# A three-stage decoder layer on 8 cores: the last item's work by halves, narrow TensorE fillers in the head, and a new order of steps

## The chip, the cores and the metric

One Trainium2 chip, 8 cores, one launch. Each core computes 4 of the 32 items (sequences) on its own; nothing passes between cores. The metric is the device time of the slowest core in microseconds: 67.94 us as the median of 3 runs (67.87 to 68.05) for the kernel before.

## The reference

```
x = x + attn(layernorm(x))        # adds its own input too: out_proj(...) + layernorm(x)
x = x + xattn(layernorm(x), ctx, ctx)
x = x + ffn(layernorm(x))
# attn: layernorm with gamma and beta, 16 heads of 8, causal within a window of 32, softmax
# xattn: 16 heads of 8 over the 128 tokens of ctx (its mask covers all), no projections
# ffn: 8-bit activations, ternary weights:
#   s = 127 / max|x|;  q = clip(round(x*s)) / s;  wq = clip(round(w / mean|w|), -1, 1) * mean|w|
#   h = square(relu(q @ wg.T)) * (q @ wu.T);  y = quant(h) @ wdq.T
```

x and ctx are (32, 128, 128) float32, the hidden width is 512.

## The kernel before

A core holds its 4 items in SBUF. An item's work is a chain of about forty named steps. Every engine has a dictionary of steps and walks the one list ORDER_TEXT (lines 47 to 76) from front to back, doing those that are its own: the text fixes the order in each engine's queue. A word such as `c2.0.3@0145` is step c2, part 0, item 3, in PSUM banks 0, 1, 4, 5. The banks of a word also fix a wait: `is_free` (line 148) lets TensorE write to a bank only when the reader of what was there before has signalled. For scores in four banks the first two and the last two are freed apart, by the reader of each half.

Head. SP issues six loads in a row: x of item 0, w_first (weights of q and k), x of items 1 to 3, w_second (all other weights), and the context twice. Items are projected in two groups, item 0 alone (`.0` of zT, xn, qp, k0, v) and items 1 to 3 together (`.1`). sstats (line 860) takes the moments of a group on VectorE, spow the inverse deviation on ScalarE, z normalises on VectorE, zT transposes on TensorE, xn evicts with gamma and beta, qp, k0, kp and v project. sk1 (line 875) spreads the keys of item 0 on VectorE, sk2 (366) those of the others on GpSimd, where ck1 (372), cv, the rounding of the weights (wround) and the residual base (sbase) also stand. wsum (838) sums the absolute weights on VectorE as soon as w_second is there, and wcross (734) adds the sums over partitions on TensorE.

Attention, once for the self stage (s) and once for the cross stage (c). s1 and c1 are scores with queries on partitions, which serve to find each row's maxima per head (smax, cmax, line 881, two halves of two banks). s2 and c2 (606, 633) are the same scores with keys on partitions. snT/cnT (641) transposes the negative maxima, sntake/cntake (497) evicts them, sneg/cneg (651) adds them to s2/c2. sexp/cexp (503) are the exps in two halves, spv/cpv (664) the products with the values, stake/ctake evicts, sOT/cOT transposes back, snorm/cnorm divides. sOn, sonT, sP and x1 project the result and add it; xstats, xpow, xq, cT, cqtake prepare the cross queries; x2 (or lx2 for the last item) adds the cross result.

Feed-forward. fstats, centre, fmax, inv, fac give the centred input and its factor; shift (on VectorE, lshift, for the last item) rounds it, xqT and xqtake turn it; gate and up (767, 775) are matmuls of 512 columns; relu (537) and square (542) run on ScalarE, gated (967) and hmax (974) on VectorE, hinv and hfac (979, 983) make the factor, hshift rounds (ScalarE at 546, VectorE at 989 for the last item), hT (783) transposes four blocks, htake (555) evicts them, dn (794) sums four matmuls, y (996) scales and adds, and store sends 64 KB.

warm (698) is a matmul of zeros, 128 by 128 weights and 512 columns, with no reader: eight ahead of the first scores, the rest in TensorE's gaps of the tail. Waits are on semaphores by count.

Of the kernel before, what the change touches and what calls it, by code (L numbers as in the profile page):

```python
# [47 lines left out]
const.0.0 warm.0.0@7 negs.0.0 fill.0.0 warm.1.0@7 slots.0.0 warm.2.0@7 sfill.0.0 const.1.0 warm.3.0@7 sstats.0.0  # L48
warm.4.0@7 slots.1.0 spow.0.0 sbase.0.0 warm.5.0@7 cfill.0.0 z.0.0 sbase.1.0 seen.0.0@0 zT.0.0@1 seentake.0.0
sbase.2.0 warm.6.0@7 xn.0.0 k0.0.0@1 qp.0.0@0 sk1.0.0 warm.7.0@7 qtake.0.0 sstats.0.1 s1.0.0@6701 spow.0.1 sbase.0.1  # L50
s2.0.0@2345 smax.0.0 z.0.1 sbase.1.1 smax.1.0 zT.0.1@6 sbase.2.1 snT.0.0@7 xn.0.1 v.0.0@0 wsum.0.0 vtake.0.0 kp.0.1@6
sntake.0.0 ck1.0.0 cv.0.0 sneg.0.0 ktake.0.1 wcross.0.0@7 sexp.0.0 sk2.0.1 qp.0.1@0 wmean.0.0 v.0.1@1 qtake.0.1
ck1.1.0 sexp.1.0 s1.0.1@2367 sk2.0.2 vtake.0.1 spv.0.0@0 smax.0.1 ck1.2.0 spv.1.0 sk2.0.3 smax.1.1 s1.0.2@4523
stake.0.0 s2.0.1@0167 wround.0.0 smax.0.2 wround.1.0 smax.1.2 ck1.3.0 snT.0.1@4 sOT.0.0@5 sntake.0.1 snT.0.2@2
snorm.0.0 sntake.0.2 wround.2.0 sneg.0.1 sexp.0.1 s2.0.2@2345 wround.3.0 wround.4.0 sexp.1.1 sOn.0.0@0 wround.5.0
sneg.0.2 spv.0.1@1 sexp.0.2 wround.6.0 spv.1.1 sonT.0.0 wround.7.0 stake.0.1 s1.0.3@6723 sexp.1.2 wround.8.0 sOT.0.1@1
sP.0.0@0 smax.0.3 spv.0.2@4 snorm.0.1 spv.1.2 x1.0.0 sOn.0.1@5 xstats.0.0 stake.0.2 s2.0.3@6701 sonT.0.1 smax.1.3
xpow.0.0 xq.0.0 sOT.0.2@2 snT.0.3@3 sP.0.1@5 snorm.0.2 sntake.0.3 cT.0.0@4 x1.0.1 sneg.0.3 cqtake.0.0 xstats.0.1
sexp.0.3 c1.0.0@2345 xpow.0.1 sexp.1.3 sOn.0.2@6 cmax.0.0 spv.0.3@7 sonT.0.2 spv.1.3 cmax.1.0 c2.0.0@0123 stake.0.3
xq.0.1 sOT.0.3@7 cnT.0.0@6 sP.0.2@4 snorm.0.3 cntake.0.0 cT.0.1@5 x1.0.2 cneg.0.0 cqtake.0.1 xstats.0.2 cexp.0.0  # L60
c1.0.1@6745 xpow.0.2 cexp.1.0 sOn.0.3@0 cmax.0.1 cpv.0.0@1 sonT.0.3 cpv.1.0 cmax.1.1 c2.0.1@2367 ctake.0.0 xq.0.2
cOT.0.0@1 cnT.0.1@0 cT.0.2@4 cnorm.0.0 sP.0.3@5 cntake.0.1 cqtake.0.2 x1.0.3 cneg.0.1 x2.0.0 xstats.0.3 cexp.0.1
c1.0.2@0145 fstats.0.0 xpow.0.3 centre.0.0 cexp.1.1 cpv.0.1@2 cmax.0.2 fpow.0.0 cpv.1.1 fmax.0.0 cmax.1.2 c2.0.2@6701
fprod.0.0 ctake.0.1 inv.0.0 xq.0.3 cnT.0.2@4 cOT.0.1@5 fac.0.0 cntake.0.2 cT.0.3@2 cnorm.0.1 shift.0.0 cneg.0.2
cqtake.0.3 cexp.0.2 x2.0.1 c1.0.3@4523 fstats.0.1 cexp.1.2 centre.0.1 fpow.0.1 xqT.0.0@6 cpv.0.2@7 cmax.0.3 xqtake.0.0
cpv.1.2 cmax.1.3 gate.0.0@6 ctake.0.2 c2.0.3@0145 relu.0.0 square.0.0 fmax.0.1 cnT.0.3@2 cOT.0.2@3 inv.0.1 fprod.0.1
cntake.0.3 fac.0.1 up.0.0@6 cnorm.0.2 shift.0.1 cneg.0.3 gated.0.0 cexp.0.3 xqT.0.1@3 warm.8.0@7 warm.9.0@7 hmax.0.0
x2.0.2 cexp.1.3 cpv.0.3@2 hinv.0.0 yscale.0.0 hfac.0.0 fstats.0.2 hshift.0.0 cpv.1.3 centre.0.2 fpow.0.2 fmax.0.2
xqtake.0.1 inv.0.2 hT.0.0@4 ctake.0.3 fac.0.2 fprod.0.2 shift.0.2 cOT.0.3@5 gate.0.1@2 htake.0.0 cnorm.0.3 xqT.0.2@3
up.0.1@0 relu.0.1 lx2.0.3 dn.0.0@1 xqtake.0.2 centre.0.3 square.0.1 fmax.0.3 gate.0.2@3 fstats.0.3 up.0.2@2 relu.0.2  # L70
warm.10.0@7 inv.0.3 fpow.0.3 fac.0.3 warm.11.0@7 lshift.0.3 square.0.2 gated.0.1 xqT.0.3@3 fprod.0.3 warm.12.0@7
xqtake.0.3 hmax.0.1 gate.0.3@3 up.0.3@0 gated.0.2 relu.0.3 warm.13.0@7 warm.14.0@7 hinv.0.1 warm.15.0@7 yscale.0.1
# [971 lines left out]
```

## Time and profile before

| | us |
|---|---|
| median of 3 runs | 67.94 (67.87 to 68.05) |
| the profiled execution | 67.47 |
| its span, core 3 (the slowest) | 65.7 |
| spans of the 8 cores, 0 to 7 | 65.0, 65.2, 64.4, 65.7, 64.5, 64.6, 65.6, 65.1 |
| busy on core 3: TensorE, VectorE, ScalarE, GpSimd | 55.7, 44.0, 40.7, 34.2 |

A timeline row gives start, duration, engine, line, operation, output<-inputs with shapes, and in brackets how long the engine was idle before and what ended that. Runs of equal operations are merged into one row (x6). PE is TensorE, PEld its weight loads, DVE VectorE, ACT ScalarE, POOL GpSimd, SP the queue that issues the loads and stores.

### The profile page before, as it was taken

The page shows a single profiled execution, that of the slowest core. Times are in us where ns is not written, and L with a number is a line of the kernel's source. Part 1 is how long each engine was busy: PE and PEld are TensorE (multiplying, and loading weights), DVE is VectorE, ACT ScalarE, POOL GpSimd, SP SyncE. Part 2 cuts the span into 40 slices and gives each one's busy share as a digit, 9 for nine tenths or more (in the row PEclk, how much of TensorE's full clock was granted, in tenths as well). Part 3 has the DMA queues.
Part 4 walks back from the last instruction along what each step waited for, and adds up shares of the span by engine and source line. Part 5 has one row for each costly group of instructions (what it writes and reads, how often), then busy time and mean ns, then how long its engine had stood idle before and what let it go on. Part 6 is the DMA issues. An engine that isn't in the chain of part 4 may idle for free.

```text
span 65.7 us, 2593 instructions; the slowest of 8 cores (64.4 to 65.7 us)
## 1 busy us (share of the span) xinstructions
PE 55.7 (85%) x1054; PEld 34.0 (52%) x1054; DVE 44.0 (67%) x125; ACT 40.7 (62%) x79; POOL 34.2 (52%) x96
## 2 busy tenths in 40 slices
...
PEclk9999999999999999999999999999999999999999
...
DMA packets 1451, 2.25 MB, mean 34 GB/s; under 512 B 160, under 2 KB 1056, under 8 KB 1440
## 3 DMA queue, kind: packets, MB, share of 16 engines
...
q8 instruction: 8, 0.13, 0.8%
q14 instruction: 3, 0.02, 0.1%
HBM read 1.84 MB, written 0.26 MB: 32 GB/s over the span
## 4 chain that ended last, share of the span: by engine, by line
PE 51%; DVE 22%; ACT 10%; issue 9%; DMA 3%; DVEq 0%; ACTq 0%
DVE c_neg L886 7%; PE psum L629 7%; PE psum L638 5%; PE psum L619 5%; PE psum L602 5%; PE psum L681 5%; PE psum L720 4%; PE psum L694 4%; ACT hidden L552 4%; DMA x_in<-in_x 3%; PE psum L791 3%; DVE hidden L971 2%; PE psum L589 2%; ACT xnT L468 2%; DVE z L872 2%
## 5 line engine op out<-in xcount | busy, mean ns | idle before, releaser
L886 DVE TENSOR_REDUCE c_neg<-psum 128x8 bf16<-128x1024 f32 x8 | 9.5, 1220 | 2.0 <-PE psum L629 2.0
L886 DVE TENSOR_REDUCE s_neg<-psum 128x8 bf16<-128x512 f32 x8 | 5.3, 684 | 7.0 <-PE psum L602 7.0
L508 ACT ACTIVATE s_exp<-psum 128x1024 f32<-128x1024 f32 x8 | 8.0, 1027 | 0.7 <-PE psum L658 0.6
L508 ACT ACTIVATE c_exp<-psum 128x1024 f32<-128x1024 f32 x8 | 7.8, 1021 | 0.7 <-PE psum L658 0.5
L703 PE MATMUL psum<-zeros 128*128 128x512 bf16 x19 | 7.0, 485 | 1.2 <-DVE zeros L816 1.2
L629 PE MATMUL psum<-c_k,c_q 32*128 32x512 f32 x32 | 4.6, 636 | 1.1 <-DVE x L909 0.8
L339 POOL TENSOR_SCALAR c_var<-c_mv 128x1 f32<-128x1 f32 x4 | 0.8, 191 | 8.8 <-DVE c_mv L858 8.8
L681 PE MATMUL psum<-c_exp,c_v 128*32 128x128 f32 x128 | 4.8, 277 | 0.5 <-ACT c_exp L508 0.5
L638 PE MATMUL psum<-c_q,c_k 32*128 32x128 f32 x128 | 4.7, 283 | 0.2
L619 PE MATMUL psum<-s_q,s_k 32*128 32x128 f32 x128 | 4.7, 283 | 0.0
L638 PEld LDWEIGHTS psum<-c_q,c_k 32*128 32x128 f32 x128 | 3.9, 186 | 1.3 <-DVE c_neg L886 1.3
L619 PEld LDWEIGHTS psum<-s_q,s_k 32*128 32x128 f32 x128 | 3.9, 186 | 1.0 <-issue 1.0
L681 PEld LDWEIGHTS psum<-c_exp,c_v 128*32 128x32 f32 x128 | 3.0, 109 | 2.7 <-ACT c_exp L508 1.5
L681 PE MATMUL psum<-s_exp,s_v 128*32 128x128 f32 x128 | 4.4, 276 | 0.0
L602 PE MATMUL psum<-s_k,s_q 32*32 32x256 f32 x128 | 4.1, 444 | 0.0
L703 PEld LDWEIGHTS psum<-zeros 128*128 128x128 bf16 x19 | 2.2, 121 | 3.1 <-DVE zeros L816 1.2
L681 PEld LDWEIGHTS psum<-s_exp,s_v 128*32 128x32 f32 x128 | 3.2, 109 | 0.9 <-issue 0.4
L422 POOL TENSOR_TENSOR x<-c_o,x 128x128 f32<-128x128 f32 x3 | 1.4, 455 | 4.3 <-DVE c_o L899 4.2
L791 PE MATMUL psum<-ident,hidden 128*128 128x128 f32 x16 | 2.5, 279 | 1.3 <-ACT hidden L552 1.0
L500 ACT CAST c_negT<-psum 128x128 bf16<-128x128 f32 x4 | 1.1, 266 | 3.9 <-PE psum L647 3.9
L369 POOL TENSOR_TENSOR s_k<-s_k,of_slot 128x512 f32<-128x512 f32 x3 | 3.1, 1041 | 0.5 <-ACT s_k L479 0.5
L515 ACT COPY s_oT<-psum 128x256 f32<-128x256 f32 x4 | 1.5, 377 | 3.0 <-PE psum L681 3.0
...
## 6 DMA issues: line engine op xcount, KB each, us to landing
...
x_in<-in_x SPq DMA_DIRECT2D x1, 192.0 KB, 3.7
...
```

The costliest lines, as they stand in the source:

```text
L369: G.tensor_tensor(s_k1[:, g], s_k[:, token(g)].unsqueeze(1).to_broadcast([128, HPC, S]), of_slot[:].unsqueeze(2).to_broadcast([128, HPC, S ...
L508: nc.scalar.activation(exp[:, g % EXPS, 2 * half:2 * half + 2, :], two_banks(scores, g, half), ACT.Exp, scale=SCALE).then_inc(emptied[scor ...
L552: nc.scalar.activation(hidden[:, g, :], hidden[:, g, :], ACT.Identity, bias=plus_round[:, 0:1], scale=h_small[:, g, 3:4]).then_inc(h_shift ...
L602: last = mm(bank("s1", g, i)[by_head(c, BLOCK), 0:HPC * SEEN], s_q[rows, queries], s_k1[rows, g, :, first:first + SEEN], start=False, stop ...
L619: mm(bank("s2", g, i)[:, by_head(j, S)], s_k1[rows, g, j, :], s_q[rows, token(g)], start=False, stop=False, skip_group_check=True)
L629: last = mm(bank("c1", g, i), c_q[rows, g, :], c_k1[rows, :, token(g)], start=True, stop=True, skip_group_check=True)
L638: mm(bank("c2", g, i)[:, by_head(j, S)], c_k1[rows, j, token(g)], c_q[rows, g, :], start=(j == 0), stop=False, skip_group_check=True)
L681: last = mm(to[VC * two:VC * (two + 1), by_head(i, S)], v[:, g].rearrange("p h c -> p (h c)")[:, first:first + VC], exp[:, g % EXPS, 2 * i ...
L694: last = tr(bank(name, g)[:, by_head(two, S)], oT[:, g, by_head(two, S)], ident[:])
L703: mm(bank("warm", i), zeros[:, 0:128], zeros[:], start=True, stop=True, skip_group_check=True)
L791: last = tr(bank("hT", g)[:, at], hidden[:, g, at], ident[:])
L886: V.tensor_reduce(neg[:, g, 2 * half:2 * half + 2, 0:HPC], two_banks(name, g, half)[:, :, 0:HPC * width] .rearrange("p i (j k) -> p i j k" ...
```

## The change

- Fillers: part number 1 of warm, where the order gives it, takes 128 columns; 22 of these stand in the head, 21 ahead of the first scores and one behind, beside six of 512 (before: eight of 512). In the tail seven of 512 (before: eleven).
- Last item, cross stage: its transposed maxima go by halves. lnT, lntake and lneg take the place of cnT, cntake and cneg, and the first exp half waits for the first lneg alone.
- Last item, feed-forward: lrelu in two halves on ScalarE; the first half is squared by multiplying twice on VectorE (relu times up, then times relu), the second by lsquare on ScalarE and lgated on VectorE; lhshift (VectorE), lhT, lhtake and dn in two halves.
- ORDER_TEXT is new: in the head, VectorE has the moments of items 1 to 3 ahead of sk1, z of items 1 to 3 ahead of both maxima of item 0, and slots.1 ahead of sstats.0; v of item 0 stands behind wcross; GpSimd has ck1.1 and wround.0 earlier. c2 of the last item gets the four banks of its c1. In the tail, hshift, htake and y of items 0 and 1 stand earlier. Many banks differ.

```diff
 ORDER_TEXT (tail of the head, and the last two items, new)
+...
+sfill.0.0 warm.4.0@7 sstats.0.0 warm.5.0@7 sbase.0.0 spow.0.0 seen.0.0@0 warm.6.1@7 z.0.0 seentake.0.0 warm.7.1@7
+warm.8.1@7 sbase.1.0 warm.9.1@7 warm.10.1@7 zT.0.0@0 sbase.2.0 warm.11.1@7 xn.0.0 warm.12.1@7 warm.13.1@7 warm.14.1@7
+warm.15.1@7 warm.16.1@7 k0.0.0@0 sstats.0.1 qp.0.0@1 warm.17.1@7 warm.18.1@7 qtake.0.0 warm.19.1@7 warm.20.1@7 sk1.0.0
+warm.21.1@7 spow.0.1 sbase.0.1 warm.22.1@7 warm.23.1@7 warm.24.1@7 warm.25.1@7 z.0.1 warm.26.1@7 s1.0.0@6701 sbase.1.1
+warm.27.1@5 zT.0.1@2 smax.0.0 sbase.2.1 xn.0.1 smax.1.0 s2.0.0@4567 wsum.0.0 ck1.0.0 snT.0.0@0 kp.0.1@1 sntake.0.0
+cv.0.0 sneg.0.0 ktake.0.1 wcross.0.0@0 ck1.1.0 sexp.0.0 qp.0.1@2 wmean.0.0 sk2.0.1 v.0.0@3 qtake.0.1 v.0.1@1 vtake.0.0
+...
+cneg.0.2 x2.0.1 xqtake.0.0 cexp.0.2 fstats.0.1 c1.0.3@6745 centre.0.1 fpow.0.1 fmax.0.1 cexp.1.2 inv.0.1 gate.0.0@0
+fac.0.1 cpv.0.2@1 fprod.0.1 cmax.0.3 shift.0.1 cpv.1.2 relu.0.0 xqT.0.1@2 cmax.1.3 ctake.0.2 up.0.0@3 lnT.0.0@0
+xqtake.0.1 cOT.0.2@1 lntake.0.0 square.0.0 up.0.1@2 gate.0.1@0 cnorm.0.2 c2.0.3@6745 relu.0.1 gated.0.0 x2.0.2
+square.0.1 fstats.0.2 lnT.0.1@0 lneg.0.0 lntake.0.1 hmax.0.0 cexp.0.3 fpow.0.2 lneg.0.1 warm.28.0@3 gated.0.1
+yscale.0.0 cexp.1.3 hinv.0.0 cpv.0.3@6 centre.0.2 hfac.0.0 fmax.0.2 hmax.0.1 hshift.0.0 fprod.0.2 cpv.1.3 inv.0.2
+hinv.0.1 fac.0.2 hfac.0.1 ctake.0.3 hT.0.0@4 shift.0.2 cOT.0.3@5 htake.0.0 yscale.0.1 xqT.0.2@6 cnorm.0.3 xqtake.0.2
+dn.0.0@4 lx2.0.3 hshift.0.1 gate.0.2@5 centre.0.3 up.0.2@6 fmax.0.3 relu.0.2 y.0.0 hT.0.1@7 inv.0.3 store.0.0
+square.0.2 fac.0.3 lshift.0.3 fstats.0.3 htake.0.1 xqT.0.3@5 gated.0.2 fpow.0.3 xqtake.0.3 dn.0.1@7 gate.0.3@5
+hmax.0.2 up.0.3@6 fprod.0.3 lrelu.0.3 warm.29.0@4 y.0.1 warm.30.0@4 lrelu.1.3 lgated.0.3 warm.31.0@4 store.0.1
+warm.32.0@4 lsquare.0.3 hinv.0.2 lgated.1.3 warm.33.0@4 hfac.0.2 warm.34.0@4 lgated.2.3 hshift.0.2 yscale.0.2 hmax.0.3
+hT.0.2@6 hinv.0.3 yscale.0.3 hfac.0.3 lhshift.0.0 htake.0.2 lhshift.0.1 lhT.0.0@5 lhT.0.1@4 lhtake.0.0 dn.0.2@6
+lhtake.0.1 dn.0.3@7 y.0.2 dn.1.3 store.0.2 y.0.3 store.0.3
 ScalarE
+            def last_half_taken(half, i):
+                act.wait_ge(filled["lnT"], half + 1)
+                rows = slice(half * 2 * RG, (half + 1) * 2 * RG)
+                nc.scalar.copy(c_negT[rows, LAST, :], bank("lnT", half)[rows, 0:S]).then_inc(emptied["lnT"], 1)
-                    act.wait_ge(filled[scores], g + 1)
+                    act.wait_ge(filled[scores], g + 1 + (half if scores == "c2" and g == LAST else 0))
+            def last_relu(g, half):
+                act.wait_ge(filled["gate"], LAST + 1)
+                at = slice(half * FF // 2, (half + 1) * FF // 2)
+                nc.scalar.activation(hidden[:, LAST, at], bank("gate", LAST)[:, at], ACT.Relu)\
+                    .then_inc(emptied["gate"] if half else last_relued, 1)
+            def last_square(g, i):
+                act.wait_ge(emptied["gate"], LAST + 1)
+                nc.scalar.activation(hidden[:, LAST, FF // 2:FF], hidden[:, LAST, FF // 2:FF], ACT.Square)\
+                    .then_inc(last_squared, 1)
 TensorE
+            def last_half_turned(half, i):
+                is_free(pe, "lnT", half)
+                pe.wait_ge(emptied["c1"], 2 * LAST + half + 1)
+...
+            def last_half_less(half, i):
+                pe.wait_ge(emptied["lnT"], half + 1)
+...
+                columns = 128 if g else 512
                 is_free(pe, "warm", i)
 VectorE
+            def last_gated(g, i):
+                if i == 0:
+                    dve.wait_ge(last_relued, 1)
+                    dve.wait_ge(filled["up"], LAST + 1)
+                    V.tensor_tensor(last_once[:], hidden[:, LAST, 0:FF // 2], bank("up", LAST)[:, 0:FF // 2], ALU.mult)\
+                        .then_inc(last_half_gated, 1)
+                elif i == 1:
+                    dve.wait_ge(last_half_gated, 1)
+                    V.tensor_tensor(hidden[:, LAST, 0:FF // 2], hidden[:, LAST, 0:FF // 2], last_once[:], ALU.mult)\
+                        .then_inc(last_half_gated, 1)
+                else:
+                    dve.wait_ge(last_squared, 1)
+                    V.tensor_tensor(hidden[:, LAST, FF // 2:FF], hidden[:, LAST, FF // 2:FF],
+                                    bank("up", LAST)[:, FF // 2:FF], ALU.mult).then_inc(emptied["up"], 1)
+            def last_half_h_shift(half, i):
+                dve.wait_ge(h_factor, LAST + 1)
+...
```

## Rows read from the trace of the kernel before

**Rows 1.** The page's second part, 40 slices of core 3: granted clock.
```profile
PEclk9999999999999999999999999999999999999999
```
**Rows 2.** Line 703 (the filler) on core 3: ns min/median/max, first and last start.
```profile
L703 PEld LDWEIGHTS psum<-zeros x19: 96/105/178, 1.2 to 58.4; 128*128 128x128 bf16 x19
L703 PE MATMUL psum<-zeros x19: 378/379/634, 1.2 to 58.6; 128*128 128x512 bf16 x19
```
**Rows 3.** Timeline of core 3, head.
```profile
1.18 2.74 PE L703 MATMUL psum<-zeros 128*128 128x512 bf16 x6 [1.18 <-DVE zeros L816]
...
1.62 0.42 SPq L303 DMA_DIRECT2D x_in<-in_x  x1
...
5.58 1.19 PE L720 MATMUL psum<-xnT,w 128*128 128x128 f32 x4 [0.23 <-ACT xnT L468]
...
9.51 0.85 DVE L872 TENSOR_SCALAR z<-x_in,s_mv,s_rstd 128x128 f32<-128x128 f32 x3
```
**Rows 4.** Timeline of core 7, head.
```profile
5.78 0.68 PE L720 MATMUL psum<-xnT,w 128*128 128x128 f32 x4 [0.93 <-ACT xnT L468]
...
10.76 1.75 DVE L840 TENSOR_REDUCE wsum<-w 128x3 f32<-128x1536 f32 x1 [0.46 <-DMA w<-in_w_second]
...
10.87 0.46 PE L730 MATMUL psum<-w,xnT 128*128 128x128 f32 x2 [0.21 <-DMA w<-in_w_second]
...
12.61 0.35 PE L738 MATMUL psum<-wsum,ones 128*128 128x3 f32 x2 [0.17 <-issue]
...
12.94 1.04 POOL L369 TENSOR_TENSOR s_k<-s_k,of_slot 128x512 f32<-128x512 f32 x1
...
14.44 0.91 PE L602 MATMUL psum<-s_k,s_q 32*32 32x256 f32 x32
```
**Rows 5.** Timeline of core 3, scores s1 of item 1.
```profile
14.89 0.90 PE L602 MATMUL psum<-s_k,s_q 32*32 32x256 f32 x32
```
**Rows 6.** Busy time of core 3 from 15 to 50 us: PE, PEld, DVE, ACT, POOL, PEclk.
```profile
15.00:50.00 35.00, 32.87 (x825) 21.78 (x807) 23.42 (x58) 20.92 (x42) 16.86 (x38) 1.00 0.02 4
```
**Rows 7.** Chain of waits of core 3 (start, us, what): c1 of items 0 and 3.
```profile
29.35 1.17 PE psum L629 x8
...
44.91 1.14 PE psum L629 x8
```
**Rows 8.** Timeline of core 3, tail.
```profile
46.13 2.35 DVE L886 TENSOR_REDUCE c_neg<-psum 128x8 bf16<-128x1024 f32 x2
...
47.39 0.37 ACT L515 COPY c_oT<-psum 128x256 f32<-128x256 f32 x1 [0.51 <-PE psum L681]
...
49.78 1.94 ACT L508 ACTIVATE c_exp<-psum 128x1024 f32<-128x1024 f32 x2 [0.18 <-PE psum L658]
...
51.61 0.81 ACT L552 ACTIVATE hidden<-hidden,plus_round,h_small 128x512 f32<-128x512 f32 x1
...
53.43 0.67 ACT L557 ACTIVATE hT<-psum,minus_round 128x512 bf16<-128x512 f32 x1
...
56.57 0.36 ACT L534 ACTIVATE xqT<-psum,minus_round 128x128 bf16<-128x128 f32 x1
...
57.48 0.60 ACT L539 ACTIVATE hidden<-psum 128x512 f32<-128x512 f32 x1 [0.56 <-PE psum L772]
...
58.11 0.63 ACT L544 ACTIVATE hidden<-hidden 128x512 f32<-128x512 f32 x1
...
58.82 0.69 DVE L971 TENSOR_TENSOR hidden<-hidden,psum 128x512 f32<-128x512 f32 x1
...
59.55 0.68 DVE L976 TENSOR_REDUCE h_small<-hidden 128x1 f32<-128x512 f32 x1
...
60.72 0.49 DVE L993 TENSOR_SCALAR hidden<-hidden,h_small 128x512 f32<-128x512 f32 x1
```
**Rows 9.** Chain of waits of core 3, its last link.
```profile
63.33 0.35 DVE y_out L999
```
**Rows 10.** DMA issues of core 3 (KB each, us to landing): x of items 1 to 3.
```profile
x_in<-in_x SPq DMA_DIRECT2D x1, 192.0 KB, 3.7
```

More of the change, by code:

```diff
@@ L47 @@
 ORDER_TEXT = """
[L48 to L72, printed above, removed]
@@ L73 @@
-hmax.0.2 square.0.3 warm.16.0@7 warm.17.0@7 hfac.0.1 warm.18.0@7 yscale.0.2 hinv.0.2 gated.0.3 hshift.0.1 hfac.0.2
-hmax.0.3 hshift.0.2 hT.0.1@0 hinv.0.3 yscale.0.3 htake.0.1 hfac.0.3 hT.0.2@3 hshift.0.3 y.0.0 htake.0.2 hT.0.3@0
-store.0.0 dn.0.1@1 htake.0.3 dn.0.2@3 y.0.1 y.0.2 store.0.1 dn.0.3@0 store.0.2 y.0.3 store.0.3
+const.0.0 warm.0.0@7 negs.0.0 fill.0.0 warm.1.0@7 slots.0.0 warm.2.0@7 cfill.0.0 slots.1.0 const.1.0 warm.3.0@7
+sfill.0.0 warm.4.0@7 sstats.0.0 warm.5.0@7 sbase.0.0 spow.0.0 seen.0.0@0 warm.6.1@7 z.0.0 seentake.0.0 warm.7.1@7
@@ new lines @@
+wround.0.0 sexp.1.0 s1.0.1@4523 sk2.0.2 vtake.0.1 spv.0.0@6 smax.0.1 ck1.2.0 spv.1.0 smax.1.1 s1.0.2@0145 sk2.0.3
+stake.0.0 s2.0.1@6723 ck1.3.0 smax.0.2 wround.1.0 smax.1.2 snT.0.1@0 sOT.0.0@1 wround.2.0 sntake.0.1 snT.0.2@4
+snorm.0.0 sntake.0.2 sneg.0.1 wround.3.0 sexp.0.1 s2.0.2@4501 wround.4.0 sexp.1.1 wround.5.0 sOn.0.0@6 sneg.0.2
+wround.6.0 sonT.0.0 spv.0.1@7 sexp.0.2 wround.7.0 sP.0.0@6 spv.1.1 x1.0.0 sexp.1.2 wround.8.0 xstats.0.0 s1.0.3@2345
+xpow.0.0 stake.0.1 spv.0.2@6 smax.0.3 sOT.0.1@7 spv.1.2 xq.0.0 snorm.0.1 s2.0.3@0123 stake.0.2 smax.1.3 sOn.0.1@4
@@ new lines @@
+snT.0.3@5 sOT.0.2@6 sonT.0.1 cT.0.0@7 sntake.0.3 snorm.0.2 sP.0.1@4 cqtake.0.0 sneg.0.3 x1.0.1 sexp.0.3 xstats.0.1
+c1.0.0@6745 xpow.0.1 sexp.1.3 sOn.0.2@0 spv.0.3@1 cmax.0.0 sonT.0.2 spv.1.3 xq.0.1 sP.0.2@0 cmax.1.0 stake.0.3
+c2.0.0@2367 x1.0.2 cT.0.1@1 cnT.0.0@4 sOT.0.3@5 xstats.0.2 cntake.0.0 cqtake.0.1 snorm.0.3 xpow.0.2 cneg.0.0 cexp.0.0
+c1.0.1@0145 xq.0.2 cexp.1.0 cpv.0.0@2 cmax.0.1 sOn.0.3@3 sonT.0.3 cpv.1.0 cmax.1.1 c2.0.1@6701 ctake.0.0 cOT.0.0@2
+cnT.0.1@3 sP.0.3@4 cnorm.0.0 cntake.0.1 cT.0.2@5 x1.0.3 cneg.0.1 cqtake.0.2 x2.0.0 xstats.0.3 cexp.0.1 c1.0.2@2345
```

75 lines of the change are left out of this document (52 added, 23 removed).

## Prediction

> **What bounds it now.** I read the page first, then the spans of the cores, the filler's line, timelines of the head on cores 3 and 7, the busy time from 15 to 50 us, the chain of waits, and the timeline of the tail. Times are of the profiled execution, 67.47 us with a span of 65.7 on core 3; what lies around the span (1.8 us) I leave alone, and its 67.47 is 0.47 under the median of the three runs, 67.94, so a gain is taken off the median.
>
> The page's clock row shows full clock in every slice of core 3 [rows 1], but a 512-column filler took from 378 to 634 ns [rows 2]: both levels, 2.4 and 1.2 GHz, occur, and the clock row doesn't show the lower one at the start. On core 3 the two first projections take 1.19 us, on core 7 0.68 [rows 3, 4]. So core 3 runs its head at the lower level, and with it the first scores (s1 of item 0). The next scores (s1 of item 1) start at 14.89 on core 3 and at 14.44 on core 7 [rows 4, 5]. Core 7 has another bound there: its weight sums start at 10.76 when w_second lands, end 1.75 later, and TensorE's wcross starts at 12.61; s1 of item 1 comes 1.83 behind that [rows 4].
>
> From 15 to 50 us TensorE is busy 32.87 of 35 [rows 6], an item each 5.2 us: c1 starts at 29.35 for item 0 and at 44.91 for item 3 [rows 7]. Behind 44.91 the chain hops between ScalarE, VectorE and TensorE: exps of item 3 at 49.78, xqtake of item 3 at 56.57, relu 57.48, maximum of hidden 59.55, y of item 3 at 63.33 [rows 8, 9]. That tail, 20.75 us with the store, holds most of what the change edits.
>
> **Head.** Of the eight wide fillers ahead of the scores, the last two give way to 21 narrow ones (a 22nd stands behind s1). The wide one that the path waited for, between qp and s1, cost core 3 about 0.4 us at the low level (six in 2.74 us, 0.43 apart) [rows 3]. A narrow one costs between 0.107 (a quarter of 0.43) and that plus its weight load, 0.105 [rows 2, 3]; I take 0.107, since the loads of the wide ones hid behind the matmul before. Ten behind qp are then 1.07 us at the low level, half at the high one; they hide behind sk1 (0.69 us on VectorE, which s1 waits for) only at the high level. I expect the denser activity to bring core 3's clock up before its first scores, as it is up on core 7.
>
> VectorE's order changes more than TensorE's. The moments of items 1 to 3 (about 0.9) move ahead of sk1: the x of these items lands 3.7 us after its issue at 1.62 [rows 3, 10], so they run from about 5.3 to 6.2, and sk1, whose k0 is there at about 6.0 at the high clock, waits 0.3. Bought with it: z of the three items (0.85 us), which stood between the two maxima of item 0 [rows 3], gets ahead of both. slots.1 ahead of the first moments costs at most 0.15 on cores whose x lands early. All that is worth 1 us or more on core 3, but not on a core like 7: wcross still waits for the landing of w_second plus the sum. And behind wcross TensorE now has v of item 0 as well, which before ran while the sum was waited for: between 0 and 0.46 [rows 4], I take 0.3. GpSimd gets ck1.1 ahead of sk2 of item 1 (0.69 more than the 13.98 at which that ended on core 7 [rows 4]): 14.67 at worst, just in time. Core 7's s1 of item 1 then starts at 12.61 + 1.83 + 0.3 = 14.74, and core 7 is the slowest. Head: 14.89 - 14.74 = 0.15 gained.
>
> **Middle.** The work is the same; banks and order differ. sP of item 0 now fills TensorE's gap of 0.2 us ahead of s1 of item 3, which waits for an exp as before; sOT, sP and cT are redistributed. Walking the queues from row to row I get c1 of item 0 0.28 earlier, then periods 0.08 longer (x1.2, xstats.2 and snorm.3 all stand behind both maxima, and c1.1 needs snorm.3's bank), 0.04 and 0.02 shorter: 0.26 gained, with bounds of 0.3 lost and 0.8 gained (all slack between 15 and 30 us).
>
> **Tail.** I count from c1 of item 3. What it loses: c2.3 is now in the same four banks as c1.3, so it waits for both maxima where it waited for one (a pair takes 2.35 us [rows 8]); and ScalarE does relu.1 and square.1 ahead of cexp.3. The halves of the maxima give back part: lneg.0 can run before lnT.1 is taken. cexp.3 comes 5.35 behind c1.3, where it came 4.87 behind (49.78 - 44.91): 0.5 lost. Then hshift.1 (0.81) and htake.1 (0.70) also go ahead of xqtake.3, while relu.1 and square.1 (0.60 + 0.63) are already out of the way; I find no idle time left on ScalarE there. xqtake.3 comes 12.0 to 12.1 behind c1.3, against 11.66: 0.4 lost.
>
> What it gains: behind the gate matmul it was relu 0.60, square 0.63, product 0.69, in a row. In halves the relu is 0.37 (the 256-column copy of this engine), the other relu and the half square run beside two half products of VectorE, and a third product closes. A half product is between 0.34 (half of 0.69) and 0.69; I take 0.40, since ScalarE's 256 columns cost 0.37 of 0.60. Chain: 0.37 + 3 x 0.40 + hfac.2 in between 0.2 = 1.8 to hmax against 2.07 (57.48 to 59.55) [rows 8]: 0.3 gained; y.1 and hmax.2, which now stand ahead of the halves on VectorE, end before. From hmax.3 to y.3 it was 3.78 (59.55 to 63.33) [rows 8, 9]: shift 0.49, transposes, a full take 0.70 that stood behind two other takes, then four matmuls. Halved: 0.68 + 0.45 (two small operations) + 0.52 for two half shifts + 0.14 + 0.42 + 0.37 + 0.14 + 0.28 = 3.0, of which 0.14 is a hand-over to TensorE, 0.42 two transposes and 0.28 two matmuls by the timeline's spacing: 0.75 gained, as dn.0.3 runs beside the second take. Six fillers instead of nine cost nothing, they stand in a gap. Tail: 0.3 + 0.75 - 0.4 = 0.65 gained; if the halves gained nothing it would be 0.4 lost, if the queue lost nothing 1.05 gained. The stores move with y.
>
> Sum: 0.15 + 0.26 + 0.65 = 1.06; I say 1.1, so 66.8.
>
> The Trainium skill bears on the fillers. Its page "TensorE: Matmul & The Clock Gate" (section "Part 3: Packing small matmuls — row/col tiling") says that a weight load overlaps matmuls in flight only when the row group differs. The fillers all use the whole array, so by that rule each would cost its load as well, and the sum would be the one of rival B below, 68.4 and not 66.8; the wide fillers' spacing of 0.43 speaks against the rule here. The same page ("Part 1: The HAM clock gate") says that the moment at which the clock rises differs from run to run, which is what cores 3 and 7 show side by side.
>
> **Rivals.**
> A. The bank wait rules the tail. c2.3 behind both maxima and the longer ScalarE queue (0.81 + 0.70 ahead of xqtake.3, uncovered) cost 1.3 instead of 0.4: 67.8, within 0.3% of now. For it: ScalarE's rows stand close together there already. Against: relu.1 and square.1 leave the same queue.
> B. Slower: the fillers get in the way. Place: the ten between qp and s1 and the six ahead of k0. Price: at 0.21 each (load plus matmul) they are 3.4 us at the low level where gaps hold about 1.5, so s1 of item 0 comes 1.9 later, its maxima and wcross 1.5 later than on core 7 now: 68.4. It decides from about 0.17 us a filler. Against: the row of six in 2.74.
> C. The clock does not come up earlier on such cores. Then ten fillers cost 1.07 where one cost 0.43, and the head gains nothing: 67.0.
> D. The 0.47 by which the runs exceed the profiled one is a later rise of the clock on the worst core; the dense fillers remove that as well: 66.3.
>
> **Numbers.** Forecast 0.50 (its own range 66.3 to 67.3), A 0.13, B 0.07, C 0.15, D 0.15. A measurement of this kernel tells 0.3% (0.2 us) from nothing. Faster: forecast, C, D and a quarter of A, 0.83; within 0.3%: 0.10; slower: B, 0.07. The range goes from 65.9 (D with the middle's bound) to 67.9.
>
> **What would show it.** Right: on every core the first projections take 0.68 and s1 of item 0 0.9; s1 of item 1 starts at the latest about 2.1 behind wcross, on the core whose w_second landed last; cexp.3 5.3 to 5.4 behind c1.3, xqtake.3 about 12.0; hmax.3 about 1.8 behind the first half relu; y.3 3.0 behind hmax.3. Narrow fillers 0.11 apart or less. Wrong: fillers 0.2 apart (B); projections of 1.19 us still on some core (C); xqtake.3 over 12.7 behind c1.3 (A); an idle ScalarE between cexp.3 and xqtake.3, which would mean another wait that I have not seen.

## The result and the profile after

The changed kernel takes 68.62 us in the median of 20 runs (68.11 to 69.86), the kernel before 67.92 in as many (67.55 to 68.86): 1.0096 of it, 95% interval 1.0071 to 1.0122. It is slower by 1%, and 66.8 had been forecast. The medians here and below are over all runs, while a ratio leaves out the runs in which one die was slower than the other, so the two can differ by 0.2 us. The profiled execution took 68.22 us, 1.8 of it outside the span.

The spans of the changed kernel, by core:
```profile
core 0: 66.4 us, clock 0.970
core 1: 65.1 us, clock 1.000
...
core 4: 66.0 us, clock 0.978
```
Core 1 is faster than core 3 of before (65.7), core 0 is slower, with the same program. So the milestones are set side by side on all cores. c1.3 stands for c1 of item 3, and so on. The first line of the table is a time from the start of the span, every other one the distance between the starts of two instructions, read from the timelines (a range is over the eight cores):

| us | before | changed |
|---|---|---|
| start of s1 of item 1 | 13.70 to 14.89 | 13.78 to 14.11 |
| from there to c1.3 | 29.95 to 30.05 | 30.51 to 31.36 |
| c1.3 to cexp.3 | 4.84 to 4.87 | 5.57 |
| c1.3 to xqtake.3 | 11.63 to 11.66 | 12.28 |
| xqtake.3 to hmax.3 | 2.98 | 2.77 |
| hmax.3 to y.3 | 3.78 | 3.40; 3.51 on cores 0 and 4 |
| y.3 to the end | 2.3 | 2.3; 3.30 on core 0, 2.77 on core 3 |

Core 0 against core 3 of before: -0.84 + 0.50 + 0.63 - 0.21 - 0.27 + 0.98 = 0.79, and the spans differ by 0.77 (66.43 and 65.66). The head gained more than forecast. All of it was given back, mainly by four things.

**One: TensorE's list of instructions.** The second scores of item 1 (s2), 32 matmuls, on cores 1 and 4 of the changed kernel:
```profile
16.79 1.17 PE L646 MATMUL psum<-s_q,s_k 32*128 32x128 f32 x32
...
16.78 1.67 PE L646 MATMUL psum<-s_q,s_k 32*128 32x128 f32 x32
```
Same work, half a microsecond more on core 4, and no semaphore in it. Call every matmul, weight load and wait on TensorE's list an entry, and count them. Core 4 stands still behind entry 698 for 0.40 us, cores 2, 5, 6 and 7 lose 0.2 to 0.3 there, and cores 3, 4, 5 and 7 stand still behind entry 1210 for 0.24 (measured from one start to the next). The two are 512 entries apart, and e9 below stalls at 954, half-way: the ends of blocks of 256 entries. The page's DMA part has a queue for instructions, with 9 transfers of about 16 KB (eight before):
```profile
q8 instruction: 9, 0.15, 0.9%
```
That these transfers are fetches of TensorE's list is read from their times. In the changed kernel one starts 0.6 to 0.9 us after entry 442 is passed and takes 0.9 to 1.3, and on all eight cores the entry behind the 698th runs 1.3 to 1.6 us after it has landed. In the traces of all runs no entry behind the 698th, the 954th or the 1210th runs sooner than 1.2 us after the landing. Entries 442 to 698 are worked off in 3.1 us in the changed kernel, in 3.55 before. With a fetch of 0.9 us (15.30 to 16.22 on core 1) 3.1 us is just enough, with one of 1.3 (15.34 to 16.61 on core 4) it isn't. The 22 narrow fillers are 44 entries, as each has its weight load; that is 34 more on the list ahead of s2 than five wide ones.

**Two: the middle.** Rows of core 1 of the changed kernel, TensorE between the exps of items 1 and 2:
```profile
21.71 0.49 PE L797 MATMUL psum<-w,s_onT 128*128 128x128 f32 x2
22.13 0.64 PE L725 MATMUL psum<-s_exp,s_v 128*32 128x128 f32 x16
...
23.67 0.65 PE L725 MATMUL psum<-s_exp,s_v 128*32 128x128 f32 x16
24.24 0.44 PE L738 MATMUL psum<-ident,s_oT 128*128 128x128 f32 x2
24.61 0.64 PE L725 MATMUL psum<-s_exp,s_v 128*32 128x128 f32 x16
```
The change puts sP of item 0 and sOT of item 1 between the halves of the value products. What that costs is measured in e15 below.

**Three: the tail.** Core 3 of the changed kernel:
```profile
46.00 2.35 DVE L947 TENSOR_REDUCE c_neg<-psum 128x8 bf16<-128x1024 f32 x2
...
48.49 0.99 PEld L665 LDWEIGHTS psum<-c_q,c_k 32*128 32x128 f32 x32 [0.29 <-DVE c_neg L947]
48.49 1.17 PE L665 MATMUL psum<-c_q,c_k 32*128 32x128 f32 x32
...
50.21 1.94 ACT L519 ACTIVATE c_exp<-psum 128x1024 f32<-128x1024 f32 x2
...
56.93 0.36 ACT L545 ACTIVATE xqT<-psum,minus_round 128x128 bf16<-128x128 f32 x1
...
59.70 0.69 DVE L1054 TENSOR_REDUCE h_small<-hidden 128x1 f32<-128x512 f32 x1
...
60.87 0.63 DVE L1070 TENSOR_SCALAR hidden<-hidden,h_small 128x256 f32<-128x256 f32 x2
...
61.37 0.63 PE L834 MATMUL psum<-ident,hidden 128*128 128x128 f32 x4 [0.48 <-DVE hidden L1070]
...
61.81 0.84 ACT L583 ACTIVATE hT<-psum,minus_round 128x256 bf16<-128x256 f32 x2 [0.20 <-PE psum L834]
...
63.10 0.35 DVE L1076 SCALAR_TENSOR_TENSOR y_out<-psum,h_small,x 128x128 f32<-128x128 f32 x1 [0.42 <-PE psum L859]
```
c2.3 starts 3.85 behind c1.3 (44.64), when the second of the two maxima ends (46.00 + 2.35 = 48.35); before it was 2.66 (47.57 - 44.91).

**Four: the last stores.** DMA issues from 61 us to the end, core 0 and then core 1:
```profile
q8 instruction: 1, 0.02, 1.8%
issues: line engine op xcount, KB each, median us to landing
out<-y_out SPq DMA_DIRECT2D x2, 64.0 KB, 2.4
...
out<-y_out SPq DMA_DIRECT2D x2, 64.0 KB, 1.6
```
On cores 0 and 3 the ninth fetch runs under the last store (63.30 to 64.83 on core 0). On the other six it comes after the end.

Core 0 is also one of four whose clock falls before the end, here at 62.48 (the page's clock row, 1.66 us a digit). On cores 0 and 4 it falls ahead of y.3, and hmax.3 to y.3 takes 3.51 there in place of 3.40:
```profile
PEclk9999999999999999999999999999999999999855
```

### The profile page after: what moved, and what is told of

Read it like the earlier page. It is cut to its first block, busy times and chain, and to the rows that moved or that the text cites. A ratio compares the mean times of both kernels' runs of the same rounds, so it can differ in the third digit from the quotient of the medians.

```text
span 66.4 us, 2631 instructions; the slowest of 8 cores (65.1 to 66.4 us)
## 1 busy us (share of the span) xinstructions
PE 54.7 (82%) x1068; PEld 34.5 (52%) x1071; DVE 44.5 (67%) x128; ACT 41.1 (62%) x82; POOL 34.3 (52%) x96
## 3 DMA queue, kind: packets, MB, share of 16 engines
HBM read 1.84 MB, written 0.26 MB: 32 GB/s over the span
## 4 chain that ended last, share of the span: by engine, by line
PE 63%; DVE 13%; ACT 11%; issue 7%; another core or an unknown queue 1%; DVEq 0%; ACTq 0%
PE psum L725 11%; PE psum L665 7%; PE psum L646 7%; PE psum L656 5%; PE psum L748 5%; PE psum L629 4%; PE psum L738 3%; PE psum L766 3%; PE psum L640 2%; PE psum L702 2%; PE psum L797 2%; ACT hT L577 2%; DVE c_neg L947 2%; PE psum L616 2%; ACT c_exp L519 2%
## 5 line engine op out<-in xcount | busy, mean ns | idle before, releaser
L748 PE MATMUL psum<-zeros 128*128 128x128 bf16 (+1 forms) x34 | 6.2, 327 | 1.2 <-DVE zeros L877 1.2
L748 PEld LDWEIGHTS psum<-zeros 128*128 128x128 bf16 x35 | 3.0, 110 | 3.6 <-issue 1.7
L629 PE MATMUL psum<-s_k,s_q 32*32 32x256 f32 x128 | 3.5, 383 | 0.0
L970 DVE TENSOR_TENSOR x<-psum,base 128x128 f32<-128x128 f32 x4 | 1.1, 286 | 3.5 <-PE psum L797 3.3
L380 POOL TENSOR_SCALAR c_k<-c_kT,of_slot 128x512 f32<-128x512 f32 x4 | 2.8, 693 | 1.1 <-DMA c_kT<-in_ctx_t 1.1
L505 ACT CAST s_negT<-psum 128x128 bf16<-128x128 f32 x4 | 1.1, 267 | 3.4 <-PE psum L674 3.4
```

Source lines behind the costliest of these rows:

```text
L380: G.tensor_scalar(c_k1[:, i, :], c_kT[:], of_slot[:, i:i + 1], 1.0, ALU.mult, ALU.mult)\
L629: last = mm(bank("s1", g, i)[by_head(c, BLOCK), 0:HPC * SEEN], s_q[rows, queries], s_k1[rows, g, :, first:first + SEEN], start=False, stop ...
L748: mm(bank("warm", i)[:, 0:columns], zeros[:, 0:128], zeros[:, 0:columns], start=True, stop=True, skip_group_check=True)
```

## Experiments

The kernel before was run beside each group of experiments: 67.91, 68.14, 67.84, 68.04, 67.90 us. So the ratios are the numbers to compare. "Few" stands for five 512-column fillers in the places of the 22 narrow ones.

**e1, e2: the head alone.** The changed order up to s1 of item 0, then the old one; e2 with few.
```diff
-... zT.0.0@1 ... k0.0.0@1 qp.0.0@0 sk1.0.0 warm.7.0@7 ... s1.0.0@6701 ...
+... warm.6.1@7 ... k0.0.0@0 sstats.0.1 qp.0.0@1 warm.17.1@7 ... s1.0.0@6701 ...   (e1)
+... warm.6.0@7 ... k0.0.0@0 sstats.0.1 qp.0.0@1 warm.9.0@7 ... s1.0.0@6701 ...    (e2)
```


> The new head alone (order, banks and the 22 narrow fillers up to s1 of item 1), with the old middle and tail. Theory 1 (the head gains what the trace after shows, the middle and the tail lose it, and a ninth 16 KB fetch of TensorE's instructions late in the program adds to that): s1 of item 1 at 13.8 to 14.1 on every core, from there to y of item 3 the 48.4 of before, but TensorE's list is longer than that of the changed kernel, so a fetch falls into the last 5 us on some cores and the end comes up to 1 us later there; time 67.2 to 67.9. Theory 2 (the fetches don't matter, only order and banks do): the same starts, no late end, 67.1. Theory 3 (the loss is in the head too, by contention that spans hide): over 67.9.

> As the run before, but the 22 narrow fillers are 5 wide ones (512 columns), which makes TensorE's list 34 instructions shorter. Theory 1: the clock still rises by 6.6 us on every core, no fetch late in the program, the end 2.3 behind the last y on every core: 66.9 to 67.2. Theory 2: the same time as the run before within 0.2. If the narrow form of the fillers matters to the clock: it rises as late as 9 us on some cores and s1 of item 1 starts at 14.5 or later there.

e1: 68.14 us, ratio 1.0018 (0.9985 to 1.0051), more than the 67.9 that had been expected at most. e2: 67.12, **0.9856** (0.9807 to 0.9905), as expected. The new head is worth 0.8 us by the medians and 1.0 by the ratio, and the narrow fillers take all of it. In e2 the clock was up by 7.2 us on every core, s1 of item 1 started at 13.59 to 14.28 and c1.3 came 29.9 to 30.0 behind. In e1 it came 30.2 to 30.8 behind. Core 0 of e1:
```profile
16.83 1.17 PE L622 MATMUL psum<-s_q,s_k 32*128 32x128 f32 x31
18.36 0.37 PE L622 MATMUL psum<-s_q,s_k 32*128 32x128 f32 x1 [0.36 <-issue]
```
This is behind entry 698, and the entry starts 0.63 us after its neighbour and 1.51 us after the fetch landed (16.85). "issue" means that the profile shows nothing that the engine waited for. Four cores stall so, by 0.32 to 0.63. And e1's runs are 2.4 us longer than their longest span in the median, e2's 1.84.

**e3: the tail alone**, with the old head and middle, changed from c1.2 on. **e4: the changed kernel with few.**

> The old head and middle up to c1 of item 2, and the changed tail from there (c2 of item 3 in c1's banks, last item by halves, new order of the feed-forward). Theory 1: cexp.3 5.5 behind c1.3 where it was 4.9, xqtake.3 12.3 where it was 11.7, y.3 18.4 to 18.5 where it was 18.4: the time is that of the kernel before within 0.2. If the tail is what makes the changed kernel slower: 0.5 or more over the kernel before.

> The changed kernel with 5 wide fillers in place of its 22 narrow ones, so TensorE's list is 34 instructions shorter and its 256-instruction blocks begin elsewhere. Theory 1 (fetches): no ninth fetch before the end, the end 2.3 behind the last y on every core, the stalls of 0.24 and 0.40 us inside s2 of items 1 and 3 gone or moved: 0.3 to 0.8 less than the changed kernel, about 67.9 to 68.3. Theory 2 (order and banks alone): as the changed kernel, 68.6.

e3: 68.04, ratio 1.0023 (0.9997 to 1.0049); every milestone of the tail as in the changed kernel (5.57, 12.28, 2.77, 3.40; on the two cores whose clock falls at 62 us 3.5), and 2.3 from y.3 to the end on all cores. The tail gains nothing. It also costs something ahead of c1.3: from c1.2 to c1.3 it is 5.34 us (5.44 on one core) for 5.17 to 5.21 before. e4: 67.74, 0.9971 (0.9936 to 1.0006), less than the 67.9 to 68.3 expected, so in the changed kernel too the narrow fillers cost 0.0125 of the time, 0.85 us. In e4 c1.3 is 30.5 to 30.6 behind s1 of item 1: without stalls the middle still loses 0.5.

**e5: 17 narrow fillers in place of 22** in e1.
```diff
-22 words warm.6.1@7 ... warm.27.1@5
+17 of them
```


> The new head in front of the old middle and tail as in e1_head_narrow, with 17 of the 22 narrow fillers (10 entries less on TensorE's instruction list). Theory of the instruction blocks: in the traces of e1 and of the changed kernel TensorE passes the 256 entries from the 698th back to the 442nd in 3.1 us, and stands 0.3 to 0.6 us still at the 698th on the cores on which the 16 KB instruction fetch took 1.3 us and not 0.9; with 10 entries less ahead of it the same stretch of 256 takes 3.5 us by the trace of e1, and no core stalls there: 67.1 to 67.5 us, near e2_head_few's 67.12. Rival, every narrow filler costs its share of the 1.0 us between e1 (22) and e2 (none): five less give 0.23, so 67.9 us. Rival, the narrow fillers do it through the clock: a core with a late rise, no change at the 698th entry.

68.21 us, ratio 0.9972 (0.9929 to 1.0016). Half of the expectation held: c1.3 is back at 29.9 to 30.0 behind s1 of item 1 on all cores, no stall at 698. The time isn't: on five cores the clock rose at 9.75 to 10.55 us. Core 5 of e5, at the low level:
```profile
5.78 1.19 PE L725 MATMUL psum<-xnT,w 128*128 128x128 f32 x4
6.77 0.95 PE L707 MATMUL psum<-zeros 128*128 128x128 bf16 x7
```
With 22 it was up by 7.2 us on all 16 cores of e1 and the changed kernel, so in these three profiles it hung on the last five. The expectation had named this rival for one core and given it no price.

**e6: the middle alone**, old head, old tail.

> The old head, the changed order from the second item's keys to the third context scores, the old tail; no narrow filler and no halved step. If the switches between full-array and 32-row work in the changed middle cost what its traces show (s1 of the last item to c1 of the first 0.05 to 0.4 longer, the three periods 5.39, 5.10, 5.35 for 5.16, 5.19, 5.21): c1.3 0.3 to 0.5 us further behind s1.1 than the 30.0 of before on every core and 68.2 to 68.4 us. If the whole loss of the changed middle is instruction fetches: c1.3 at 30.0 behind s1.1 and 67.9 us. If the middle does what the prediction wanted (0.26 gained): 67.65.

68.53, ratio 1.0037 (0.9997 to 1.0076). c1.3 is 30.5 to 30.9 behind s1 of item 1, 0.5 lost on the best core. Four cores stall behind entry 698, by 0.33 to 0.60, although no filler was added. Core 5, within sneg (the negative maxima added to s2):
```profile
18.73 0.39 PE L659 MATMUL psum<-s_negT,ident 32*128 32x128 bf16 x13
19.50 0.23 PE L659 MATMUL psum<-s_negT,ident 32*128 32x128 bf16 x3 [0.39 <-issue]
```
TensorE wasn't fast here: entries 442 to 698 take 3.8 us on the cores that don't stall. The fetch was late. On the four that do, it started 1.4 to 1.8 us after entry 442, not 0.6 to 0.9, and the entry behind the 698th again runs 1.4 to 1.6 after the landing. What makes a fetch start late is not shown.

**e7, e8: halves in the tail**, on top of e2: in e7 only the last shift, turn, take and down product; in e8 relu, square and product as well, with hmax.2 ahead of them on VectorE.
```diff
-hfac.0.3 hT.0.2@5 hshift.0.3 ... hT.0.3@0 ... htake.0.3 ... dn.0.3@0
+hfac.0.3 hT.0.2@5 lhshift.0.0 lhshift.0.1 ... lhT.0.0@0 ... lhT.0.1@4 lhtake.0.0 ... lhtake.0.1 dn.0.3@7 ... dn.1.3
```


> e2_head_few (67.12 us) with only the last shift, turn, take and down projection of the last item halved, everything up to the last maximum of the gated values as before. In the changed kernel hmax.3 to y.3 takes 3.4 us against 3.78 before: if that is the halves' own gain, 66.75 us and hmax.3 to y.3 of 3.4. If the predicted 3.0 holds once nothing else is queued between, 66.4. If the halved steps only gained since y.1 and dn.1 had been done earlier there, 3.7 or more and 67.1.

> e7 with relu, square and the gating product of the last item halved as well; the last item's maxima of the context scores and their turn stay whole and in the old place. In the changed kernel xqtake.3 to hmax.3 takes 2.77 us against 2.98 before: if that gain is the halves' own, 0.2 below e7, 66.55 us. Rival: hmax of the third item now stands ahead of the halves on VectorE and takes their place: no gain over e7. In both cases cexp.3 must be back at 4.87 behind c1.3 (5.57 in the changed kernel), as the bank that c2.3 shared with c1.3 there, and the halved maxima, are gone.

e7: 67.45, ratio 0.9874 (0.9811 to 0.9936), not distinguishable from e2. hmax.3 to y.3 is 3.68, a gain of 0.10. On core 3 of e7 ScalarE evicts whole hidden tiles (htake) from 60.06 to 61.55, ahead of the half takes; in the changed kernel htake.1, dn.1 and y.1 stand earlier, and it is 3.40. e8: 68.42, 1.0038 (1.0000 to 1.0076), 1.1 us worse than e7. cexp.3 is at 4.87 in both. Core 2 of e8:
```profile
56.97 0.69 DVE L1052 TENSOR_REDUCE h_small<-hidden 128x1 f32<-128x512 f32 x1
...
57.64 0.40 DVE L1037 TENSOR_TENSOR last_once<-hidden,psum 128x256 f32<-128x256 f32 x1
58.08 0.42 DVE L1041 TENSOR_TENSOR hidden<-hidden,last_once 128x256 f32<-128x256 f32 x1
```
The first half relu had been done since about 56.8, but hmax.2 stood in front: xqtake.3 to hmax.3 took 3.60 instead of 2.98. TensorE stands idle for 1.7 us there (before and in e7 0.9), and on four of the eight cores the clock then fell at 61.0 to 61.6, with 4.30 to 4.52 us from hmax.3 to y.3 in place of 3.75. The longest span of this profile is another one, core 0 (66.7 us): its clock rose at 10.06, with e2's head. So five wide fillers don't rule the late rise out. In the nine runs with them and no waits between them (e2, e4, e7, e8, e10, e11, e13, e14, e15) it shows on 2 of 71 cores, with the old head (before, e3, e6) on 12 of 24.

**e9, e10: entries without matmuls.** e2 with 34 waits for a semaphore long set, in e9 behind the first wide fillers, in e10 behind the last matmul.
```diff
                 mm(bank("warm", i), zeros[:, 0:128], zeros[:], start=True, stop=True, skip_group_check=True)
+                if 0 < i < 7:
+                    for _ in range(6 if i < 5 else 5):
+                        pe.wait_ge(zeros_set, 1)
```


> e2_head_few (67.12 us, five wide fillers, no narrow one), with 34 waits for a semaphore that was set long before put behind its first wide fillers, while the matmul array works these off: 51 ns each by the trace, no work, no array time, but 34 more entries on TensorE's instruction list, so that its 256-entry blocks end at the same places of the work as in e1_head_narrow. Theory of the instruction blocks: what the 22 narrow fillers cost (1.0 us from e2 to e1) comes back without them: stalls of 0.3 to 0.6 us at the 698th entry on the cores with a fetch of 1.3 us, a ninth fetch, 2.2 to 2.5 us from the longest span to the time of the run in place of 1.8, 67.9 to 68.2 us. Rival, the narrow matmuls themselves are the cost: 67.1 to 67.3 us, no stall at the 698th entry, 1.8 us. If the waits only push the fillers later and the clock rises late on some cores, these show it (9 to 10 us), and the other cores decide.

> e2_head_few with the same 34 waits behind its last matmul, where TensorE has nothing left to do: the blocks ahead stand as in e2, only the ninth block is entered, some us before the end. If entering the ninth block costs what it seems to (2.4 and 2.1 us between longest span and time in e1 and e5, 1.8 in all kernels of under 2234 entries; or a fetch under the last stores, which end 0.5 to 1.0 later, as on cores 0 and 3 of the changed kernel): 67.5 to 67.9 us. If not: 67.1 to 67.2 us and 1.8.

e9: 68.66 us, ratio **1.0101** (1.0055 to 1.0147). e10: 67.06, **0.9892** (0.9848 to 0.9936). The waits became 17 entries, two waits each. So the cost came back with no narrow matmul in the kernel, but not as I had it. Half the entries put the block ends elsewhere, and two cores stall behind entry 954, by 0.3 us. One core's clock rose at 10.54. And the runs are 2.1 to 2.8 us longer than their longest span, in e10 1.74 to 1.80; that last 0.8 us lies behind the end of every span. With 17 entries the list of either run ends at about the 2234th, and e10 has no ninth fetch, so it doesn't show what a ninth block costs.

**e11: whole maxima** in e4.
```diff
-lnT.0.0@0 ... lntake.0.0 ... lnT.0.1@0 lneg.0.0 lntake.0.1 ... lneg.0.1
+cnT.0.3@0 cntake.0.3 ... cneg.0.3
```


> e4_after_few (67.74 us) with the last item's maxima turned, taken and subtracted whole instead of by halves, all else and the banks as there (c2.3 on the four banks of c1.3). The lateness of cexp.3 (5.57 behind c1.3 for 4.87 before) is c2.3 waiting for the second maximum, since it shares all four banks with c1.3: it starts 3.85 behind c1.3, before 2.66. If that is the cause, cexp.3 doesn't come back with whole maxima but is 0.2 to 0.4 later still (5.8 to 6.0), and the kernel 67.9 to 68.1 us. If the halved steps themselves are the cause (three more instructions and two more waits each way), cexp.3 comes back to 4.9 to 5.2 and the time to 67.4.

68.32, ratio 1.0068 (1.0041 to 1.0095), cexp.3 6.00 behind c1.3. Core 1:
```profile
48.23 1.17 PE L664 MATMUL psum<-c_q,c_k 32*128 32x128 f32 x32
...
50.37 1.94 ACT L518 ACTIVATE c_exp<-psum 128x1024 f32<-128x1024 f32 x2 [0.51 <-PE psum L701]
```
c2.3 again starts 3.86 behind c1.3. The halved maxima gain 0.43; c2.3 in c1.3's banks costs 1.13 with whole maxima (6.00 for 4.87).

**e12: e4 with 68 such waits** (34 entries) behind the first wide fillers. **e13: e2 with 120 behind the last matmul.**

> e4_after_few (67.74 us: the changed kernel with five wide fillers for its 22 narrow ones) with 68 waits for a semaphore long set behind its first wide fillers; e9's trace shows that two such waits make one entry of 51 ns, so this puts 34 entries on the list, as many as the 22 narrow fillers had over the five wide ones, and the block ends come to the same places of the work as in the changed kernel (698th and 1210th entry within s2), with no narrow matmul in it. If what the narrow fillers cost (0.88 us from e4 to the changed kernel's 68.62) is the list, it comes back whole: 68.4 to 68.8 us, with stalls of 0.24 us at the 1210th entry and up to 0.6 at the 698th on some cores. If part of it is the matmuls themselves, 67.7 to 68.2. Cores whose clock rises at 9 to 10 us (fillers pushed later) are told apart by it.

> e2_head_few with 120 waits (60 entries of 51 ns, 3.1 us) behind its last matmul, so that TensorE passes its 2234th entry some time before the last store lands. e10 with 17 entries there cost nothing (67.06 us, 1.77 us between longest span and run), e9 with 17 in the head cost 1.5 us, 0.8 of it behind the last store. If a ninth block costs only where TensorE comes to it after the end, as in e9, this costs at most the 3.1 us of waits themselves that reach past the last store (0.3 to 0.6 us, as the last matmul starts 2.6 ahead of the end): 67.1 to 67.7 us and 1.8 us. If entering a ninth block costs by itself (a fetch under the stores, as on cores 0 and 3 of the changed kernel): a fetch at 62 to 65 us in the trace and 67.9 us or more.

e12: 70.26, ratio 1.0293 (1.0239 to 1.0348). An entry of two waits takes 0.106 us, not 0.051; the fillers stood 0.65 apart and the clock rose at 8.9 to 10.0 us on seven cores, so its time can't be compared. Its places can. Core 2:
```profile
18.87 1.17 PE L645 MATMUL psum<-s_q,s_k 32*128 32x128 f32 x31
20.24 0.37 PE L645 MATMUL psum<-s_q,s_k 32*128 32x128 f32 x1 [0.20 <-issue]
```
Four cores stall behind entry 698 by 0.24 to 0.47 and four behind entry 1210 by 0.24, where e4 has none: the places and sizes of the changed kernel, without a narrow matmul. And on core 0, alone with the clock up early, the ninth fetch runs from 63.88 to 65.43 under the last store, with 3.42 from y.3 to the end. e13: 71.82, ratio 1.0529 (1.0470 to 1.0587), as 60 entries of 0.106 us, 6.4 us, outlast the stores; I had mis-sized them. What it tells: the ninth fetch comes at 64.9 to 65.9 on all cores, behind the stores, no long stop follows, and the time outside the span stays 1.85.

**e14, e15: steps of the middle put back** in e4: sP.0 and sOT.1 behind the value products; in e14 sP.2 behind c2.0 too.
```diff
-spv.0.1@7 sexp.0.2 wround.7.0 sP.0.0@6 spv.1.1 ... spv.0.2@6 smax.0.3 sOT.0.1@7 spv.1.2
+spv.0.1@7 sexp.0.2 wround.7.0 spv.1.1 sP.0.0@6 ... spv.0.2@6 smax.0.3 spv.1.2 sOT.0.1@7
```


> e4_after_few (67.74 us) with three full-array steps of the changed middle put back where they stood before: the out-projection of item 0 behind the value product's second half and not between the two halves, the turn of item 1's output likewise, and the out-projection of item 2 behind the second context scores of item 0. Theory of the switches: the split value products take 0.57 + 0.57 us where both together took 1.01, and the two steps cost what they take in full; s1 of item 2 to s1 of item 3 back from 7.10 to 6.9, the first period (c1.0 to c1.1) back from 5.39 to 5.2, 0.3 to 0.4 us less on every core: 67.35 to 67.45 us. Rival: the lost 0.5 us of the middle lies in waits on other engines that the new order brings (softmax and rounding queued behind other work), then the gaps only move: 67.7 us or more.

> e4_after_few with the first two of e14's steps put back (the out-projection of item 0 and the turn of item 1's output behind the value products, not between their halves), the third left where the change put it. In e14's trace s1 of item 2 to s1 of item 3 fell from 7.10 to 6.97 us and from there to the first context scores from 5.68 to 5.53, but the first period rose from 5.39 to 5.76. If these are separate effects, c1.3 comes 30.3 us behind s1.1 (30.6 in e4 and e14, 30.0 before) and the time is 0.2 to 0.3 below e4's ratio of 0.9971 to before: 0.993 to 0.995, 67.45 to 67.6 us. If the gaps only move, c1.3 stays at 30.6 behind and the ratio at 0.997.

e14: 67.78, ratio 0.9949 (0.9910 to 0.9988), c1.3 30.6 behind as in e4. s1.2 to s1.3 fell from 7.10 to 6.97 and the next stretch from 5.66-5.79 to 5.53, but the first period rose from 5.39 to 5.76: the third step was better where the change had put it. e15: 67.83, 0.9947 (0.9906 to 0.9988), c1.3 30.25 behind on every core, as expected. Core 1 of e15, beside the rows of the middle above:
```profile
21.48 1.08 PE L724 MATMUL psum<-s_exp,s_v 128*32 128x128 f32 x32
22.49 0.49 PE L796 MATMUL psum<-w,s_onT 128*128 128x128 f32 x2
...
23.87 1.08 PE L724 MATMUL psum<-s_exp,s_v 128*32 128x128 f32 x32
24.88 0.44 PE L737 MATMUL psum<-ident,s_oT 128*128 128x128 f32 x2
```
Whole, the two halves take 1.01 to the next instruction; split, 0.57 each (22.13 to 22.70). The two steps account for 0.3 of the middle's 0.5 to 0.6. The milestones say so on all eight cores; the intervals of the two times overlap. Of the rest, 0.15 is the period from c1.2 to c1.3 (5.34 here), which e3 shows to belong to the tail.

The best version is e2 (e10 and e7 are equal to it within their intervals): 0.8 us below the kernel before by the medians, 0.7 to 1.0 by the three ratios.

## Why the prediction was wrong

- **Head: the clock step was right, the sum too small, and one cost missing.** The clock was up by 6.6 us on all cores, as forecast. The gain of the head was taken as 0.15, bounded by wcross at 12.61 and v behind it. s1 of item 1 did stand 2.1 to 2.2 behind wcross, as forecast, but wcross started at 11.6 to 12.0, and so the latest s1 of item 1 at 14.11 for 14.74. The 12.61 came from one core of one execution. The price of a narrow filler was taken at 0.107 [rows 2, 3]. It was that at the low level (seven in 0.95 us in e5), and half at the high one:
```profile
6.15 0.72 PE L748 MATMUL psum<-zeros 128*128 128x128 bf16 x10
```
This is core 0: less the last one's 0.22, nine steps of 0.055. What the step left out is that each filler is also two entries on the list. By e2 against e1 and e4 against the changed kernel the narrow fillers cost 0.85 to 1.1 us in all, where the prediction had nothing; e9 and e12 bring the stalls back with waits in their place. Rival B, the slower side, had the right sign and size of loss (68.4) by luck: its mechanism did not occur, as no filler in a row was 0.2 apart. The rule of the Trainium skill's page "TensorE: Matmul & The Clock Gate" (section "Part 3: Packing small matmuls — row/col tiling") that I had weighed against the row does not hold for these whole-array fillers: their weight loads (median 0.098) hide behind matmuls 0.055 apart.
- **Middle: "The work is the same" was the failed step.** 0.26 gained was forecast, between 0.3 lost and 0.8 gained; it lost 0.5 on the best core (e4, e6) and up to 1.35 with stalls. I had written that sP "fills TensorE's gap". It went between two halves that take 1.01 us in one go and 0.57 each apart (e15).
- **Tail, what it loses: right mechanism, mis-sized.** cexp.3 5.57 for 5.35 and xqtake.3 12.28 for 12.0 to 12.1. Rival A's mark, 12.7, was not reached. The wait of c2.3 for the second maximum in the rows above, e8 (own banks, 4.87) and e11 (shared banks, 6.00) show the bank wait to be the cause.
- **Tail, what it gains: half of it.** gate to hmax: 0.21 for 0.3. hmax.3 to y.3: 0.38 for 0.75. The chain 0.68 + 0.45 + 0.52 + 0.14 + 0.42 + 0.37 + 0.14 + 0.28 has the right members, but reads in the rows above as 0.69 + 0.48 to the shift at 60.87, 0.50 to the transposes at 61.37, 0.44 to the takes at 61.81, 0.84 for both takes (I had counted one, 0.37), 0.45 to y. The net of the tail was 0.63 - 0.21 - 0.38 = 0.04 lost, with 0.65 gained forecast; the longer period ahead of c1.3 adds 0.15.
- **"The stores move with y"** failed on cores 0 and 3, by 0.98 and 0.45.
- **Rival C** (the clock no earlier) did not occur; **D** had something in it: with eight cores the latest clock sets the time, and a head that makes the late rise rare is worth 0.8 us in the median (e2). In three profiles with the old head (before, e3, e6) the clock rose at 8.9 to 10.5 us on 2, 5 and 5 cores of 8.

Open: what decides whether the ninth fetch starts under the stores (2 cores of 8, and 1 of 8 in e12) or after the end; why it is 0.3 to 0.8 us behind the span in e1, e5 and e9, and not in the changed kernel nor in e10; what makes a fetch start late (e6); and the last 0.1 us of the middle. That the fetch under the store is what delays it is an inference from three cores, on which both occur, against all other cores, on which neither does.
